# Layer 0's pair inputs for two of eight chunks, selected by TensorE instead of loaded through HBM

## The chip, the cores and the metric

The kernel runs on the 8 cores of one Trainium2 chip, 64 of 512 batch rows on each; the cores exchange nothing. The metric is the device time in microseconds of the slowest core.

## What is computed

39 embedding rows of 32 numbers are looked up per batch row; three layers multiply fields with fields or hidden rows, mix the products by a weight matrix and apply relu; sums over the 32 numbers go into a small dense tower.

```python
hidden = x                                       # B, 39, 32
for i in range(3):
    z = jnp.einsum('bmd,bnd->bmnd', x, hidden).reshape(B, -1, D)
    cur = jnp.einsum('bcd,co->bod', z, Ws[i]) + bs[i][None, :, None]
    cur = jax.nn.relu(cur)                       # 200 rows
    if i != 2:
        hidden, direct = cur[:, :100, :], cur[:, 100:, :]
    else:
        direct = cur
    finals.append(direct)
z = jnp.sum(jnp.concatenate(finals, axis=1), axis=-1)
h = jnp.maximum(jnp.concatenate([z, dense_ctx], axis=1) @ W_top1 + b_top1, 0.0)
h = jnp.maximum(h @ W_top2 + b_top2, 0.0)
y = h @ W_top3
```

## The kernel before

A core's 64 batch rows are 8 chunks of 8, each 256 columns wide (8 batch rows x 32 numbers). The work is a list of passes (layer, chunk): layer 0 of chunks 0 to 3 first, then layer 1 of a chunk and layer 0 of the chunk four ahead in turn, then layer 2 of all. A pass is cut into units of at most 7 tiles of products; units 0 and 1 are chunk 0 of layer 0, 2 and 3 chunk 1, 4 chunk 2, 5 chunk 3, and 6 to 10 are layer 1 of chunk 0.

Layer 0 is symmetric, so a field is multiplied only with the fields up to 19 places behind it: 117 rows (39 fields x 3 turns) and 7 tiles of partners. The two triangles of W0 are added on VectorE ahead of it (`fold`, L546). All weights are split into a float32r part and a rest, as are the products: `make_products` (L584, VectorE) writes z, `make_hi` (L445, ScalarE) its rounded copy z_hi, `make_lo` (L598, VectorE) the rest z_lo, and `mix_unit` (L664, TensorE) multiplies z_hi with both weight parts (400 columns) and z_lo with one (200 columns) into a PSUM bank. At a pass's end `copy_mix` (L452, ScalarE) and `add_main` (L604, VectorE) add the halves, `turn` (L679, TensorE) transposes them, and `activate` (L456, ScalarE) applies bias and relu; `store_hidden` (L478, issued on ScalarE's queue) puts the hidden rows to HBM.

The inputs take this way. GpSimd gathers the rows of a chunk in three indirect DMAs (L423) into 104 partitions. SyncE's `store_x` writes them to x_rows in HBM (L303 for chunk 0, L288), with some rows repeated behind the 39 so that partners wrap. `load_pairs` reads x_own (L314, each field three times) and pairs (L322, the 7 partners of each row) into one of PAIR_SLOTS buffers. For layers 1 and 2 `load_grid` reads fields (L342) and hidden (L332) in three parts. Raw weights of layer 1 come in five pieces (`load_raw`, L263), and `split_hi` (L438, ScalarE) and `split_lo` (L551, VectorE) split piece n behind unit 4 + n.

Every engine runs its instructions in the order written; semaphores tie them. VectorE makes the products of unit k + 1 before z_lo of unit k, so it waits for a unit's inputs while the rest of the previous one is open:

```python
            for k in range(len(UNITS)):
                if k + 1 < len(UNITS):
                    make_products(k + 1)
                make_lo(k)
```

SyncE's queue is written out by hand for the opening (L363 to L388), and what stands behind a wait there waits too. ScalarE activates pass p three units behind its end: chunk 0 behind make_hi of unit 4, which needs the pairs of chunk 2. Layer 1 of chunk 0 begins with z<-fields of unit 6, which needs hidden and the first fields.

## Time and profile before

| what | us |
|---|---|
| median of 3 runs (lowest, highest) | 408.78 (408.23, 408.91) |
| the profiled execution | 408.38 |
| its span, first to last instruction, slowest core (7) | 406.6 |
| spans of the 8 cores | 401.2 to 406.6 |
| TensorE busy | 356.4 |
| VectorE busy | 342.9 |
| ScalarE busy | 217.6 |
| GpSimd busy | 26.4 |

Times within the profile are counted from the first instruction of the core. The profiled execution's own time is 1.8 us over its span, and 0.4 us under the median of the runs. PE is TensorE, PEld its weight load, DVE VectorE, ACT ScalarE, POOL GpSimd, SPq and ACTq the DMA issues of SyncE and ScalarE.

### The profile page before, as it was taken

To read this page: it belongs to the slowest core of one execution; us is meant where nothing else is said; L and a number is where in the kernel's file an instruction comes from. 1 tells how busy PE (TensorE), PEld (TensorE's weight loads), DVE (VectorE), ACT (ScalarE), POOL (GpSimd) and SP (SyncE) were. 2 spreads that over 40 slices of the span, in tenths; PEclk is the share of its full clock that TensorE was granted. 3 is DMA by queue.
4 is the path that set the end of the run, shared out by engine and by line. 5 is a ranking of instruction groups with operands and counts; after the bars stand their busy time and mean duration, and the time that the engine had idled before them with its cause. 6 is when DMAs were issued, how large, how long until landed. Compare 5 with 4: busy or idle time off the path is not lost.

```text
span 406.6 us, 5888 instructions; the slowest of 8 cores (401.2 to 406.6 us)
## 1 busy us (share of the span) xinstructions
PE 356.4 (88%) x2356; PEld 351.2 (86%) x2356; DVE 342.9 (84%) x234; ACT 217.6 (54%) x510; POOL 26.4 (7%) x29
## 2 busy tenths in 40 slices
PE   0066476999999999999998999999999999999982
PEld 0056366989999999999997999999999999999981
DVE  0236459999999999999999999999999999999720
ACT  1112526457375463847565646576765767576610
POOL 3776000000000000000000000000000000000000
PEclk9996966999999999999999999999999999999995
DMA  4359869898986709567756373988366472810000
GB/s 140 85 110 227 233 171 239 229 240 202 246 210 188 194 20 261 159 189 220 190 142 193 86 198 83 227 215 228 117 157 161 109 201 70 238 33 0 2 0 0
DMA packets 24067, 63.12 MB, mean 155 GB/s; under 512 B 7399, under 2 KB 12939, under 8 KB 23937
## 3 DMA queue, kind: packets, MB, share of 16 engines
q1 hardware_dynamic: 20725, 59.70, 55.7%
q10 hardware_dynamic: 2548, 2.74, 2.2%
q0 software_dynamic: 768, 0.32, 0.9%
q8 instruction: 18, 0.29, 0.4%
q14 instruction: 8, 0.07, 0.1%
HBM read 60.58 MB, written 2.17 MB: 154 GB/s over the span
## 4 chain that ended last, share of the span: by engine, by line
PE 65%; DVE 17%; DMA 8%; issue 3%; POOL 2%; SPq 1%; ACT 1%; DVEq 0%
PE mix L664 61%; DVE z L584 7%; DVE z_lo L598 6%; DVE w_split L551 3%; DMA pairs<-x_rows 2%; POOL gathered L423 2%; PE mix L679 2%; DMA hidden_rows<-activated 2%; DMA hidden<-hidden_rows 1%; DMA gathered<-table,table_rows 1%; DMA all_ids<-ids 1%; PE mix L710 1%; DVE copied L604 1%; SPq L288 1%; SPq L314 0%
## 5 line engine op out<-in xcount | busy, mean ns | idle before, releaser
L664 PE MATMUL mix<-w_split,z_hi 126*128 126x400 f32 (+2 forms) x1104 | 225.4, 354 | 26.3 <-ACT z_hi L445 24.1
L664 PEld LDWEIGHTS mix<-w_split,z_hi 126*128 126x128 f32 (+2 forms) x1104 | 201.2, 193 | 26.9 <-issue 24.1
L445 ACT ACTIVATE z_hi<-z 126x1792 fp32r<-126x1792 f32 (+5 forms) x91 | 136.9, 1505 | 114.8 <-DVE z L584 114.8
L598 DVE TENSOR_TENSOR z_lo<-z,z_hi 126x1792 fp32r<-126x1792 f32 (+5 forms) x91 | 161.0, 1770 | 0.3 <-ACT z_hi L445 0.3
L664 PEld LDWEIGHTS mix<-w_split,z_lo 126*128 126x128 f32 (+2 forms) x1104 | 139.6, 196 | 18.7 <-DVE z_lo L598 18.5
L664 PE MATMUL mix<-w_split,z_lo 126*128 126x200 f32 (+2 forms) x1104 | 141.5, 279 | 14.8 <-DVE z_lo L598 14.8
L584 DVE TENSOR_TENSOR z<-fields,hidden 126x1792 f32<-126x1792 f32 (+3 forms) x81 | 144.6, 1786 | 11.0 <-PE mix L664 5.4
L490 ACT ACTIVATE mix<-mix,bias 100x32 f32<-100x32 f32 x176 | 45.3, 260 | 0.0
L490 ACT ACTIVATION_READ_ACCUMULATOR mix<-mix,bias 100x1 f32 x176 | 36.8, 209 | 0.0
L584 DVE TENSOR_TENSOR z<-pairs,x_own 117x1792 f32<-117x1792 f32 (+2 forms) x10 | 16.4, 1650 | 23.1 <-DMA pairs<-x_rows 22.5
L452 ACT ACTIVATE copied<-mix 128x400 f32<-128x400 f32 x24 | 12.1, 505 | 43.8 <-PE mix L664 32.3
L423 POOL DMA_INDIRECT gathered<-table,table_rows x24 | 26.0, 1084 | 6.5 <-issue 6.2
L438 ACT ACTIVATE w_split<-w_raw 126x1400 fp32r<-126x1400 f32 (+4 forms) x12 | 13.9, 1155 | 11.0 <-DVE w_raw L546 5.8
L604 DVE TENSOR_TENSOR copied<-mix,copied 128x400 f32<-128x400 f32 x24 | 13.7, 569 | 5.1 <-ACT copied L452 5.1
L551 DVE TENSOR_TENSOR w_split<-w_raw,w_split 126x1400 fp32r<-126x1400 f32 (+4 forms) x12 | 16.2, 1349 | 1.7 <-ACT w_split L438 1.7
L679 PE MATMUL mix<-ident,copied 128*100 128x128 f32 x96 | 15.5, 286 | 0.8 <-DVE copied L604 0.8
L456 ACT ACTIVATE activated<-mix,bias 100x256 f32<-100x256 f32 (+1 forms) x26 | 11.0, 462 | 1.3 <-PE mix L679 1.3
L679 PEld LDWEIGHTS mix<-ident,copied 128*100 128x100 f32 x96 | 10.7, 134 | 0.9 <-DVE copied L604 0.9
L546 DVE TENSOR_TENSOR w_raw<-w_raw,mirror 117x800 f32<-117x800 f32 (+1 forms) x2 | 1.8, 884 | 8.7 <-DMA mirror<-w_mirror 8.7
L438 ACT ACT_TABLE_LOAD x1 | 1.3, 1283 | 4.4 <-issue 4.4
L592 DVE TENSOR_REDUCE mixed<-activated 100x8 f32<-100x256 f32 x8 | 3.3, 411 | 0.0
L710 PE MATMUL mix<-t,top 128*128 128x64 f32 x16 | 3.1, 375 | 0.0
(21 smaller groups left out, 16.5 us busy)
## 6 DMA issues: line engine op xcount, KB each, us to landing
fields<-x_rows SPq DMA_DIRECT2D x16, 882.0 KB
fields<-x_rows SPq DMA_DIRECT2D x16, 756.0 KB
fields<-x_rows SPq DMA_DIRECT2D x16, 640.0 KB, 11.6
pairs<-x_rows SPq DMA_DIRECT2D x6, 819.0 KB
hidden<-hidden_rows SPq DMA_DIRECT2D x16, 252.0 KB
w_raw<-w SPq DMA_DIRECT2D x4, 689.1 KB
w_raw<-w SPq DMA_DIRECT2D x4, 590.6 KB
hidden<-hidden_rows SPq DMA_DIRECT2D x16, 128.0 KB, 9.5
```

Source lines behind the costliest of these rows:

```text
L423: pool.indirect_dma_start(out=gathered[0:GATHER, c, q, :], out_offset=None, in_=table, in_offset=bass.IndirectOffsetOnAxis(ap=table_rows[0 ...
L438: act.activation(piece_half(n, HI), piece_raw(n), ACT.Copy).then_inc(w_hi_made[n], 1)
L445: act.activation(z_hi[k % Z_SLOTS][area(k)], z[k % Z_SLOTS][area(k)], ACT.Copy).then_inc(hi_made, 1)
L452: act.activation(copied[:], mix[p % BANK_SLOTS][:, :, 0:MIX], ACT.Copy).then_inc(passes_copied, 1)
L456: return act.activation(out, turned(p)[:, blocks, P * half:P * (half + 1)], ACT.Relu, bias=bias[0:HIDDEN, PASSES[p][0], half:half + 1])
L490: last = act.activation(place, place, ACT.Relu, bias=bias[0:HIDDEN, layer, half:half + 1], accum_out=mixed[0:HIDDEN, part, CHUNK_BATCH * c ...
L551: dve.tensor_tensor(piece_half(n, LO), piece_raw(n), piece_half(n, HI).bitcast(F32), ALU.subtract).then_inc(w_lo_made[n], 1)
L584: dve.tensor_tensor(z[k % Z_SLOTS][rows, tiles], many, one.unsqueeze(1).to_broadcast([rows.stop, tiles.stop, CHUNK]), ALU.mult).then_inc(p ...
L598: dve.tensor_tensor(z_lo[k % Z_SLOTS][area(k)], z[k % Z_SLOTS][area(k)], z_hi[k % Z_SLOTS][area(k)].bitcast(F32), ALU.subtract).then_inc(l ...
L604: dve.tensor_tensor(copied[:], mix[p % BANK_SLOTS][:, :, MIX:2 * MIX], copied[:], ALU.add).then_inc(totals_made, 1)
L664: mm = pe.matmul(place[:, b, 0:len(halves) * MIX], part[k % Z_SLOTS][rows, i, P * b:P * (b + 1)], w[layer][rows, halves[0]:halves[-1] + 1, ...
L679: last = pe.transpose(turned(p)[:, b, P * half:P * (half + 1)], copied[:, b, HIDDEN * half:HIDDEN * (half + 1)], ident[:])
```

## The change

For chunks 0 and 1, layer 0's inputs are no longer loaded from x_rows. The gathered rows are copied within SBUF into x_fed, 39 rows of 256 columns (`feed_x`, SyncE, three DMAs for a chunk). to_rows holds eight 0/1 matrices of 39 x 117, which VectorE writes once from pieces of the identity. `select` multiplies x_fed with one of them (TensorE, plain f32, 256 columns), which gives x_own or one tile of partners in 117 rows, in the two banks of top_mix in turn: one product for x_own, then pairs of tiles. ScalarE copies x_own to SBUF (`copy_own`); VectorE makes z straight from the bank, two tiles at a time, and so counts several products per unit (PRODUCTS). Five selections stand ahead of the first mixing, five between the mixings of units 0 and 1 (SELECTED_BEHIND).

Raw weights and the mirror are loaded in all 128 rows (the host pads W0's to 128), fold and split of W0's second half move behind the first products, layer 1's pieces are split behind units 2 to 6 instead of 4 to 8, SyncE's opening is written anew, x_rows of chunks 0 and 1 (needed for layers 1 and 2) are stored later, and PAIR_SLOTS is 4.

```diff
-PAIR_SLOTS = 5
+PAIR_SLOTS = 4
...
+FED = 2
+WRAPPED = FIELDS + TURNS * PARTNER_TILES - 1
+OWN_ROWS = -1
+def selections(k):
+    p, first, count = UNITS[k]
+    layer, c = PASSES[p]
+    if layer > 0 or c >= FED:
+        return []
+    own = [(OWN_ROWS, 1)] if first == 0 else []
+    return own + [(first + i, min(2, count - i)) for i in range(0, count, 2)]
+SELECTIONS = [(k, start, count) for k in range(END_UNIT[FED - 1]) for start, count in selections(k)]
+PRODUCTS_OF = [max(1, sum(start != OWN_ROWS for start, _ in selections(k))) for k in range(len(UNITS))]
+PRODUCTS = [sum(PRODUCTS_OF[:k + 1]) for k in range(len(UNITS))]
...
+SELECTED_BEHIND = {(0, 0): (5, 6), (0, 1): (7,), (1, 0): (8,), (1, 1): (9,)}
+FIRST_SELECTIONS = 5
...
-SPLIT_BEHIND = {4 + n: FIRST_PIECE[1] + n for n in range(LAYER_PIECES)}
+SPLIT_BEHIND = {2 + n: FIRST_PIECE[1] + n for n in range(LAYER_PIECES)}
...
-            source = (w0, w1, w2)[layer][rows_of(layer, first), first:first + count]
-            engine.dma_start(piece_raw(n), source).then_inc(raw_loaded[n], 16)
+            engine.dma_start(raw[layer][:, LO, first:first + count], (w0, w1, w2)[layer][:, first:first + count]
+                             ).then_inc(raw_loaded[n], 16)
...
-            engine.dma_start(mirror[0:PAIR_ROWS, first:first + count], w0_mirror[:, first:first + count]
+            engine.dma_start(mirror[:, first:first + count], w0_mirror[:, first:first + count]
...
+        def selection(n):
+            _, _, count = SELECTIONS[n]
+            return top_mix[0:PAIR_ROWS, n % 2, 0:count * CHUNK]
...
+            def feed_x(c):
+                for q in range(GATHERS):
+                    if c == 0:
+                        sp.wait_ge(gathered_first[q], 16)
+                    elif q == 0:
+                        sp.wait_ge(gathered_chunk[c], 16 * GATHERS)
+                    sp.dma_start(x_fed[c][GATHER_FIELDS * q:GATHER_FIELDS * (q + 1)].rearrange("f (b d) -> f b d", d=DIM),
+                                 gathered[0:GATHER, c, q]).then_inc(fed_loaded[c], 16)
...
+            for start, count in [(0, FIELDS), (FIELDS, WRAPPED - FIELDS)]:
+                sp.dma_start(wrapped[0:FIELDS, start:start + count], identity[0:FIELDS, 0:count]).then_inc(wrapped_loaded, 16)
+            feed_x(0)
             load_mirror(sp, W0_PIECES - 1)
+            load_raw(sp, FIRST_PIECE[1])
             store_x(0)
-            load_pairs(0)
+            feed_x(1)
+            load_raw(sp, FIRST_PIECE[1] + 1)
+            store_x(2)
+            load_raw(sp, FIRST_PIECE[1] + 2)
+            load_pairs(2)
+            store_x(3)
             store_x(1)
-            store_x(2)
-            load_pairs(1)
-            store_x(3)
-            load_pairs(2)
+            load_raw(sp, FIRST_PIECE[1] + 3)
+            load_pairs(3)
+            load_fields(0, 0, 0, UNIT, 0)
             store_x(4)
-            load_raw(sp, FIRST_PIECE[1])
-            load_pairs(3)
+            load_fields(0, 0, UNIT, FIELD_TILES[0] - UNIT, 1)
+            load_raw(sp, FIRST_PIECE[1] + 4)
             store_x(5)
-            load_fields(0, 0, 0, UNIT, 0)
-            store_x(6)
-            load_raw(sp, FIRST_PIECE[1] + 1)
-            store_x(7)
             wait_stored(0)
             load_hidden(0, 0, 0)
-            load_fields(0, 0, UNIT, FIELD_TILES[0] - UNIT, 1)
-            load_raw(sp, FIRST_PIECE[1] + 2)
-            load_raw(sp, FIRST_PIECE[1] + 3)
             load_hidden(0, 1, 2)
             load_fields(0, 1, 0, FIELD_TILES[1], 2)
-            load_raw(sp, FIRST_PIECE[1] + 4)
+            store_x(6)
+            store_x(7)
             sp.dma_start(mixed[HIDDEN:TOP1_ROWS], context_t).then_inc(context_loaded, 16)
...
+            def copy_own(c):
+                n = SELECTIONS.index((FIRST_UNIT[c], OWN_ROWS, 1))
+                act.wait_ge(rows_selected, n + 1)
+                act.activation(own_fed[c][0:PAIR_ROWS], selection(n), ACT.Copy).then_inc(own_copied, 1)
...
-            for n in range(W0_PIECES):
-                split_hi(n)
+            split_hi(0)
+            copy_own(0)
             for k in range(len(UNITS)):
                 make_hi(k)
+                if k < W0_PIECES - 1:
+                    split_hi(k + 1)
+                if k == END_UNIT[0] - 1:
+                    copy_own(1)
                 if k in SPLIT_BEHIND:
                     split_hi(SPLIT_BEHIND[k])
...
+                if selections(k):
+                    dve.wait_ge(own_copied, c + 1)
+                    for n, (unit, start, count) in enumerate(SELECTIONS):
+                        if unit == k and start != OWN_ROWS:
+                            dve.wait_ge(rows_selected, n + 1)
+                            dve.tensor_tensor(z[k % Z_SLOTS][rows, start - first:start - first + count],
+                                              selection(n).rearrange("p (i s) -> p i s", s=CHUNK),
+                                              own_fed[c][rows].unsqueeze(1).to_broadcast([rows.stop, count, CHUNK]),
+                                              ALU.mult).then_inc(products_made, 1)
+                    return
...
+            dve.wait_ge(wrapped_loaded, 16 * 2)
+            columns = wrapped[0:FIELDS, 0:1]
+            dve.tensor_copy(to_rows[0:FIELDS, 1 + OWN_ROWS].rearrange("p (f t) -> p f t", t=TURNS),
+                            wrapped[0:FIELDS, 0:FIELDS].unsqueeze(2).to_broadcast([FIELDS, FIELDS, TURNS])
+                            ).then_inc(to_rows_made, 1)
+            partners = bass.AP(tensor=columns.tensor, offset=columns.offset,
+                               ap=[columns.ap[0], [1, PARTNER_TILES], [1, FIELDS], [PARTNER_TILES, TURNS]])
+            dve.tensor_copy(to_rows[0:FIELDS, 1:].rearrange("p i (f t) -> p i f t", t=TURNS), partners
+                            ).then_inc(to_rows_made, 1)
+            fold(0)
+            split_lo(0)
             make_products(0)
+            fold(1)
             for k in range(len(UNITS)):
                 if k + 1 < len(UNITS):
                     make_products(k + 1)
                 make_lo(k)
+                if k == 0:
+                    split_lo(1)
...
+            def select(n):
+                k, start, count = SELECTIONS[n]
+                c = PASSES[UNITS[k][0]][1]
+                if k == FIRST_UNIT[c] and start == OWN_ROWS:
+                    pe.wait_ge(fed_loaded[c], 16 * GATHERS)
+                if n >= 2:
+                    reader, read, _ = SELECTIONS[n - 2]
+                    if read == OWN_ROWS:
+                        pe.wait_ge(own_copied, PASSES[UNITS[reader][0]][1] + 1)
+                    else:
+                        pe.wait_ge(products_made, sum(start != OWN_ROWS for _, start, _ in SELECTIONS[:n - 1]))
+                for i in range(count):
+                    mm = pe.matmul(selection(n)[:, CHUNK * i:CHUNK * (i + 1)], to_rows[0:FIELDS, 1 + start + i],
+                                   x_fed[c][0:FIELDS], start=True, stop=True)
+                mm.then_inc(rows_selected, 1)
+            def select_behind(k, part):
+                for n in SELECTED_BEHIND.get((k, part), ()):
+                    select(n)
...
+                    if n > 0:
+                        select_behind(k, 0)
...
+                select_behind(k, 1)
...
+            pe.wait_ge(to_rows_made, 2)
+            for n in range(FIRST_SELECTIONS):
+                select(n)
```

SyncE's queue, from its first instruction until it sends for the pairs of chunk 1. Before (x_own0 and pairs0 are chunk 0's):

```order
L363 DMA all_ids<-ids 104x27
L267 DMA mirror<-w0_mirror 117x600
L303 DMA x_rows<-gathered 104x2x32 x2
L288 DMA x_rows<-gathered 104x32
L314 DMA x_own0<-x_rows 117x1x256
L322 DMA pairs0<-x_rows 117x1x1024
L322 DMA pairs0<-x_rows 117x1x768
L288 DMA x_rows<-gathered 104x3x32
L288 DMA x_rows<-gathered 104x2x32
L288 DMA x_rows<-gathered 104x3x32
L288 DMA x_rows<-gathered 104x2x32
L314 DMA x_own1<-x_rows 117x1x256
```

With the change, until the pairs of chunk 2, which now go into pairs0:

```order
L332 DMA x_fed0<-gathered 13x8x32 x3
L301 DMA mirror<-w0_mirror 128x600
L296 DMA w1_raw<-w1 128x1400
L339 DMA x_rows<-gathered 104x3x32
L339 DMA x_rows<-gathered 104x32
L332 DMA x_fed1<-gathered 13x8x32 x3
L296 DMA w1_raw<-w1 128x1200
L339 DMA x_rows<-gathered 104x3x32
L339 DMA x_rows<-gathered 104x2x32
L296 DMA w1_raw<-w1 128x1400
L359 DMA x_own0<-x_rows 117x1x256
L364 DMA pairs0<-x_rows 117x1x1792
```

The two pair loads of chunks 0 and 1 are gone, and three pieces of raw w1 stand ahead of the pairs of chunk 2, where there were none.

VectorE at the start of layer 1, from the split ahead of z<-fields of unit 6 on (w1_split is layer 1's split weights). Before:

```order
L551 TENSOR_TENSOR w1_split<-w1_raw,w1_split 126x1400
L584 TENSOR_TENSOR z0<-fields0,hidden0 126x1792
L598 TENSOR_TENSOR z_lo2<-z2,z_hi2 117x1792
L604 TENSOR_TENSOR copied<-mix2,copied 128x400
L592 TENSOR_REDUCE mixed<-activated0 100x8
L551 TENSOR_TENSOR w1_split<-w1_raw,w1_split 126x1200
L584 TENSOR_TENSOR z1<-fields0,hidden0 126x1536
L598 TENSOR_TENSOR z_lo0<-z0,z_hi0 126x1792
L604 TENSOR_TENSOR copied<-mix0,copied 128x400
L551 TENSOR_TENSOR w1_split<-w1_raw,w1_split 126x1400
```

With the change:

```order
L606 TENSOR_TENSOR w1_split<-w1_raw,w1_split 126x1400
L648 TENSOR_TENSOR z0<-fields0,hidden0 126x1792
L662 TENSOR_TENSOR z_lo2<-z2,z_hi2 117x1792
L668 TENSOR_TENSOR copied<-mix2,copied 128x400
L656 TENSOR_REDUCE mixed<-activated0 100x8
L606 TENSOR_TENSOR w1_split<-w1_raw,w1_split 126x1200
L648 TENSOR_TENSOR z1<-fields0,hidden0 126x1536
L662 TENSOR_TENSOR z_lo0<-z0,z_hi0 126x1792
L668 TENSOR_TENSOR copied<-mix0,copied 128x400
L606 TENSOR_TENSOR w1_split<-w1_raw,w1_split 128x1000
```

The rows read alike, but the split ahead of z<-fields is the first of five before and the third with the change: behind it stand four splits before (1200, 1400, 1200, 1000), and two now (1200, 1000).

## Rows read from the trace of the kernel before

**Rows 1.** Windows: stretch, length, busy us of PE, PEld, DVE, ACT, POOL; clock, DMA share, GB/s

```profile
30.00:40.00 10.00, 6.38 (x26) 6.02 (x25) 5.46 (x6) 2.29 (x3) 6.70 (x6) 0.67 0.96 231
...
220.00:260.00 40.00, 39.02 (x264) 38.33 (x263) 40.00 (x26) 23.22 (x49) 0.00 (x0) 1.00 0.56 155
...
300.00:340.00 40.00, 40.00 (x275) 40.00 (x275) 38.43 (x25) 26.81 (x85) 0.00 (x0) 1.00 0.54 144
```

**Rows 2.** Cores: span and granted clock of three of the eight

```profile
core 0: 402.6 us, clock 0.965
...
core 3: 401.2 us, clock 0.961
...
core 7: 406.6 us, clock 0.961
```

**Rows 3.** Timeline of VectorE, the first product of layer 1 on core 0, then core 3

```profile
51.86 2.03 DVE L584 TENSOR_TENSOR z<-fields,hidden 126x1792 f32<-126x1792 f32 x1 [3.88 <-DMA hidden<-hidden_rows]
...
52.37 2.02 DVE L584 TENSOR_TENSOR z<-fields,hidden 126x1792 f32<-126x1792 f32 x1 [2.50 <-DMA hidden<-hidden_rows]
```

**Rows 4.** Waits, 0 to 80 us: total us, times, longest

```profile
DVE z L584 <- DMA pairs<-x_rows: 22.5, 4, 7.8
```

**Rows 5.** Timeline of core 7's engines: start, us, [idle before, and who ended it]

```profile
8.71 0.99 DVE L546 TENSOR_TENSOR w_raw<-w_raw,mirror 117x800 f32<-117x800 f32 x1 [8.71 <-DMA mirror<-w_mirror]
...
24.12 3.00 PE L664 MATMUL mix<-w_split,z_hi 117*128 117x400 f32 x8 [24.12 <-ACT z_hi L445]
...
31.99 1.23 DVE L584 TENSOR_TENSOR z<-pairs,x_own 117x1024 f32<-117x1024 f32 x1 [6.73 <-DMA pairs<-x_rows]
...
36.31 0.57 DVE L604 TENSOR_TENSOR copied<-mix,copied 128x400 f32<-128x400 f32 x1 [0.22 <-ACT copied L452]
...
39.22 2.03 DVE L584 TENSOR_TENSOR z<-pairs,x_own 117x1792 f32<-117x1792 f32 x1 [2.33 <-DMA pairs<-x_rows]
...
45.03 0.29 ACTq L478 DMA_DIRECT2D hidden_rows<-activated  x1
...
58.38 2.03 DVE L584 TENSOR_TENSOR z<-fields,hidden 126x1792 f32<-126x1792 f32 x1 [4.69 <-DMA hidden<-hidden_rows]
...
63.06 1.40 DVE L551 TENSOR_TENSOR w_split<-w_raw,w_split 126x1200 fp32r<-126x1200 f32 x1
...
64.98 1.37 ACT L438 ACTIVATE w_split<-w_raw 126x1400 fp32r<-126x1400 f32 x1 [2.85 <-DMA w_raw<-w]
...
67.13 4.56 PE L664 MATMUL mix<-w_split,z_hi 126*128 126x400 f32 x14 [2.13 <-ACT activated L456]
...
68.47 1.60 DVE L551 TENSOR_TENSOR w_split<-w_raw,w_split 126x1400 fp32r<-126x1400 f32 x1
```

**Rows 6.** Timeline of SyncE's DMA issues: start, us spent on issuing and waiting between

```profile
12.23 0.31 SPq L288 DMA_DIRECT2D x_rows<-gathered  x1
14.10 0.96 SPq L314 DMA_DIRECT2D x_own<-x_rows  x1
...
16.79 7.39 SPq L288 DMA_DIRECT2D x_rows<-gathered  x4
...
29.19 0.79 SPq L322 DMA_DIRECT2D pairs<-x_rows  x1
...
52.52 0.82 SPq L332 DMA_DIRECT2D hidden<-hidden_rows  x1
```

**Rows 7.** Timeline of TensorE's f32 products of 64 columns, in the dense tower

```profile
392.85 1.08 PE L686 MATMUL top_mix<-mixed,top 104*128 104x64 f32 x8 [0.30 <-DVE mixed L633]
...
394.66 3.09 PE L710 MATMUL mix<-t,top 128*128 128x64 f32 x16
```

**Rows 8.** Windows of 2 us in the opening, columns as in rows 1

```profile
52.00:54.00 2.00, 2.00 (x11) 2.00 (x11) 1.69 (x2) 0.15 (x1) 0.00 (x0) 0.50 0.17 45
...
58.00:60.00 2.00, 1.14 (x7) 0.81 (x5) 1.62 (x1) 0.00 (x0) 0.00 (x0) 1.00 0.87 268
```

**Rows 9.** Chain that ended last, where it passes from VectorE to TensorE

```profile
87.15 5.68 PE mix L664 x38
```

More of the change, by code:

```diff
@@ L126 @@
 TURNED_AFTER = 3
+FED = 2
[11 more added lines that the diff above has]
+PRODUCTS = [sum(PRODUCTS_OF[:k + 1]) for k in range(len(UNITS))]
+assert all(PASSES[p] == (0, p) for p in range(FED)) and FED >= 2
+SELECTED_BEHIND = {(0, 0): (5, 6), (0, 1): (7,), (1, 0): (8,), (1, 1): (9,)}
+FIRST_SELECTIONS = 5
+assert FED == 2 and END_UNIT[0] == 2 and len(SELECTIONS) == 2 * FIRST_SELECTIONS
 LO, HI = 0, 1
@@ L184, in tower @@
             mirror = sb(place, "mirror", [P, PARTNER_TILES, MIX])
+            x_fed = [sb(place, f"x_fed{c}", [P, CHUNK]) for c in range(FED)]
+            own_fed = [sb(place, f"own_fed{c}", [P, CHUNK]) for c in range(FED)]
+            wrapped = sb(place, "wrapped", [P, WRAPPED])
+            to_rows = sb(place, "to_rows", [P, 1 + PARTNER_TILES, PAIR_ROWS])
         with ExitStack() as place:
@@ L226, in tower @@
         w_lo_made = [sem(f"w_lo_made{n}") for n in range(len(PIECES))]
-        pairs_loaded = [[sem(f"pairs_loaded{s}_{part}") for part in range(2)] for s in range(PAIR_SLOTS)]
+        pairs_loaded = [sem(f"pairs_loaded{s}") for s in range(PAIR_SLOTS)]
+        wrapped_loaded, fed_loaded = sem("wrapped_loaded"), [sem(f"fed_loaded{c}") for c in range(FED)]
+        to_rows_made, rows_selected, own_copied = sem("to_rows_made"), sem("rows_selected"), sem("own_copied")
         grid_loaded = [[sem(f"grid_loaded{s}_{part}") for part in range(3)] for s in range(GRID_SLOTS)]
@@ L289, in store @@
                                  gathered[0:GATHER, c, first:first + count]).then_inc(x_stored[c], 16)
-                if c > 0:
+                if c == 0:
+                    for q in range(GATHERS):
+                        sp.wait_ge(gathered_first[q], 16)
+                else:
                     sp.wait_ge(gathered_chunk[c], 16 * GATHERS)
-                    store(0, GATHERS, 0)
+                store(0, GATHERS, 0)
+                if c >= FED:
                     store(0, REPEATED_GATHERS, FIELDS)
-                    return
@@ L296, in store_x @@
-                for q in range(GATHERS):
-                    sp.wait_ge(gathered_first[q], 16)
-                    if q < REPEATED_GATHERS:
-                        first = x_rows[c, q * GATHER_FIELDS, :]
-                        rows = bass.AP(tensor=first.tensor, offset=first.offset,
-                                       ap=[[DIM, GATHER], [FIELDS * CHUNK, 2], [1, DIM]])
-                        sp.dma_start(rows, gathered[0:GATHER, c, q:q + 1].to_broadcast([GATHER, 2, DIM])
-                                     ).then_inc(x_stored[c], 16)
-                    else:
-                        store(q, 1, q * GATHER_FIELDS)
+                else:
+                    store(0, 1, FIELDS)
@@ L314, in load_pairs @@
                 sp.dma_start(x_own[slot][0:PAIR_ROWS],
                              x_rows[c, 0:FIELDS, :].unsqueeze(1).to_broadcast([FIELDS, TURNS, CHUNK])
-                             ).then_inc(pairs_loaded[slot][0], 16)
-                for part, (start, count) in enumerate(units_of(p)):
-                    first = x_rows[c, start:start + count, :]
-                    partners = bass.AP(tensor=first.tensor, offset=first.offset,
-                                       ap=[[CHUNK, FIELDS], [PARTNER_TILES * CHUNK, TURNS], [1, count * CHUNK]])
-                    sp.dma_start(pairs[slot][0:PAIR_ROWS, start:start + count].rearrange("p i s -> p (i s)"), partners
-                                 ).then_inc(pairs_loaded[slot][part], 16)
+                             ).then_inc(pairs_loaded[slot], 16)
@@ L734, in lay_out @@
     raw = given("L0_rec_W0").reshape(FIELDS, FIELDS, MIX)
-    w0 = np.zeros((FIELDS, TURNS, PARTNER_TILES, MIX), raw.dtype)
-    w0_mirror = np.zeros_like(w0)
+    w0_rows, mirror_rows = (np.zeros((P, PARTNER_TILES, MIX), raw.dtype) for _ in range(2))
+    w0, w0_mirror = (a[:PAIR_ROWS].reshape(FIELDS, TURNS, PARTNER_TILES, MIX) for a in (w0_rows, mirror_rows))
     m = np.arange(FIELDS)
@@ L743, in lay_out @@
             w0_mirror[:, turn, tile] = raw[partner, m]
[L744 removed]
+    shared["w0"], shared["w0_mirror"] = w0_rows, mirror_rows
     for layer in (1, 2):
```

36 lines of the change are left out of this document (20 added, 16 removed).

## The prediction

> **What bounds the kernel now.** I read the windows of the page first: which engine is full, and when. From 220 to 260 us VectorE is busy for all 40.00 us and TensorE for 39.02; from 300 to 340 TensorE for all 40.00 and VectorE for 38.43 [rows 1]. From some 65 us on one of the two is always full, so nothing waits there that could be removed, and this change adds or removes nothing there. From 30 to 40 us it is another picture: TensorE 6.38, VectorE 5.46, the DMA engines 0.96 busy at 231 GB/s [rows 1]. The opening is bound by what arrives.
>
> Next the cores against each other. Core 0 starts its first layer-1 product (z<-fields) at 51.86 us and has a span of 402.6; core 3 starts it at 52.37 and ends at 401.2; core 7 starts it at 58.38 and ends at 406.6 [rows 2, 3, 5]. From that product to the end they need 350.7, 348.8 and 348.2 us. So the time is the moment of that product plus a nearly fixed rest, and I call the moment T. What moves T on the slowest core moves the result one for one.
>
> Then the waits up to 80 us: VectorE stands 22.5 us for pairs<-x_rows, in four waits [rows 4]. The timeline gives the chain that sets T [rows 5]: the pairs of chunk 2 let VectorE start at 39.22; products, z_hi, a weight split and the activation of chunk 0 take until 45.03, when hidden_rows is stored (5.8 us); SyncE sends for it at 52.52 (7.5 us, the store among other transfers) [rows 6]; it is there at 58.38 (5.9 us). The ten microseconds before 39.22 are one load: SyncE sent for those pairs at 29.19 [rows 6].
>
> **The change part by part.**
>
> *Chunks 0 and 1.* Removed are two stores' second halves, two x_own and four pair loads (2 x 936 KB), and with them the way through HBM. SyncE can send the third gather on at 12.23; the wait for a store of such rows, which begins there, ends at 14.10 [rows 6]. I take the same 1.9 us for the copy into x_fed, so PE starts to select at 14.1. Added are 16 f32 products of 256 columns. No such shape is in the trace. The nearest f32 products have 64 columns; the trace shows two instructions for each (16 for 8 products into t2_mix), at 1.08/8 = 135 ns per instruction at the full clock and 3.09/16 = 193 ns a little later [rows 7]. If columns cost nothing, a product is 2 x 0.135 = 0.27 us; if its time grows with them, 4 x 2 x 0.193 = 1.54 us. The first z_hi products, 400 columns in one instruction, take 375 ns each (8 in 3.00) [rows 5], which makes 2 x 256/400 x 0.375 = 0.48 us for two instructions. I take 0.9 us while the engine is slow, between that and 1.54, and half of it later. The clock rises again once the engine has worked: from 52 to 54 us it is busy throughout and granted 0.50, the 1.2 GHz level, and from 58 to 60 it has 1.00, 2.4 GHz [rows 8].
>
> The Trainium skill (FP8 and Floating Point Precision, TensorE Precision Notes) has true FP32 as four passes through the array; as an estimate that is 4 x 256 columns at the 0.94 ns that z_hi shows, 0.96 us a product, or 15.4 us for all 16 at the slow clock. By itself that rule speaks against selecting in f32. Two instructions per product agree with more than one pass; whether there are four no row shows, and the sum goes by 0.9.
>
> Eight products stand ahead of the first mixing: 14.1 + 7.2 = 21.3 us, against 24.12 now [rows 5]. The other eight follow between the mixings of units 0 and 1, in TensorE's idle time (6.38 busy of 10 [rows 1]). A product made from PSUM takes 0.57 us for 400 columns [rows 5], so 0.7 for 512; VectorE makes six of these and two of 256, about 5 us where four instructions took 4.4. ScalarE's two copies (about 0.5 us each) lie under TensorE's next pair. The two copies that make to_rows and the two small identity loads come before the fold at 8.71, ahead of which VectorE is idle [rows 5]; fold and split of the second half go behind the first products. I cost all of these at nothing as long as the pairs of chunk 2 come last: VectorE then has them done at about 34, see the rivals.
>
> *Pairs of chunk 2.* Their place in SyncE's queue moves up past both loads of chunks 0 and 1, but behind three pieces of raw w1. SyncE's wait for the gathers of chunk 2 ended at about 23.3: its four stores took 7.39 us from 16.79, most of it waiting [rows 6]. The gathers don't move, so from there: two stores, 0.9; a raw piece, 1.0; the wait for the store, about 1.5; x_own, 0.8: the pairs are sent for at 27.5, 1.7 us earlier. Ahead of them in transfer now stand the third raw piece, 717 KB, own and pairs, 936 KB, together 1.65 MB. From 31.99 to 39.22 the same kind of mix moved half of pairs 1, one store, own and pairs 2, 1.35 MB at 188 GB/s [rows 5]; the window has 231 GB/s [rows 1]. Between 8.8 and 7.2 us from about 26: 33.2 to 34.8. I take **34.5, 4.7 us earlier**.
>
> *From there to T.* The steps on the engines stay: 5.8 us, so the store goes out at 40.3. It competes with pairs 3, both fields loads and the last raw pieces as it does now: 7.5 us, 47.8. The hidden load is then behind fields part 1, raw piece 4 and store 5 in its queue: by bytes (some 3.3 MB from 37 us at 188 to 231 GB/s) that queue is empty between 51 and 55. Bounds for the arrival: 49.5, if store and load each find free engines (2 us less for each than now), and 56, if they are behind all of it. I take 47.8 + 5.9 = 53.7, rounded to **T = 54.0, 4.4 us earlier**.
>
> *After T.* Layer 1's raw weights arrive earlier, and their splits move forward (see VectorE's order with the change). Of the five, four now stand behind T, and two will: those of 1200 and 1400 elements, 1.40 and 1.60 us [rows 5], have gone into idle time. VectorE has no gap from T until 87.15, where the chain passes to TensorE [rows 5, 9], so this is **3.0 us** more. TensorE's side agrees: it starts unit 6 only at 67.13, behind an activation that ScalarE makes late because it waited 2.85 us for a raw piece [rows 5]. With the raw weights there, it is T + 2.0 + 1.8 + 1.0 + 0.8 = 59.6 (product, z_hi, split of 1000, activation): 7.5 us earlier.
>
> *Raw weights in 128 rows.* 11 or 2 more rows of zeros or padding, up to 9% more bytes: 0.3 us at worst on a 700 KB piece at 231 GB/s; in favour nothing that a row here prices. Taken at nothing. The Trainium skill (DMA: Bandwidth & Descriptors, Why a DMA increments its semaphore by 16 and not by 1) has the number of engines of a transfer as the largest up to 16 that divides the outer sizes: 13 for 117 rows, 14 for 126, 16 for 128. As an estimate the five w1 pieces, 2.9 MB or 12.8 us at 231 GB/s, would then need 1.5 us less, and T with them. No row names an engine, so the trace can't confirm it. *PAIR_SLOTS* 5 to 4: the first reuse is chunk 6's, for which chunk 2's products are long made; nothing.
>
> **Sum.** 4.4 + 3.0 = 7.4 us: span 406.6 to 399.2, the profiled execution 408.38 to 401.0. The median of the runs lies 0.4 higher, so I predict **401.4 us**; with the bounds of T (49.5 to 56) this case reaches from 397 to 403.4.
>
> **The rivals.**
> 1. *The store and the load of hidden_rows find free engines*, T = 49.5 or below: 401.4 - 4.5 = 397, or 395 with the raw weights faster too. For it: between 52 and 54 us the DMA engines are only 0.17 busy [rows 8], so there is slack to be used. Against it: even on those idle engines the load took 5.9 us. Chance 0.16.
> 2. *TensorE becomes the bound of the opening, and the kernel is slower.* If a product costs 1.54 us at the slow clock and the clock doesn't rise, 16 take 24.6 us; and the mixing of units 0 to 2 among and behind them some 13 more (3.00 for the first of its six steps [rows 5]), so chunk 0 is turned only at 14.1 + 24.6 + 13 = 52, some 12 us later than now; even if half of that is taken back, T is 64.4 and the result 408.8 + 6.0 - 3.0 = 411.8. At 0.9 us throughout, never halved, VectorE gets to chunk 2's products at about 41 and the result is 408.8 + 1.6 - 3.0 = 407.4. It decides from chunk 2's products at 42.2 on: there the loss eats the 3.0 us. Gathers that come later behind raw pieces of w1 would do the same by the same point. Against: the rise of the clock within some six microseconds of work [rows 8]. Chance 0.18, half of it slower.
> 3. *The head start is given back*: T moves, but a later load (pairs 4, the fields of chunk 1, stored behind the hidden load now) makes VectorE wait, and the result is within a microsecond of 408. Against: between T and 87 us the chain holds no transfer now, and every one of those loads is sent for earlier too. Chance 0.08, of which 0.05 within 0.2%.
>
> My forecast has the remaining 0.58. A measurement of this kernel tells a change from none at about 0.2% (0.8 us). The range for 8 in 10 takes in the first rival's near part and the milder case of the second: 396 to 407.5. Faster: 0.58 + 0.16 + 0.09 + 0.01 = 0.84; within 0.2%: 0.06; slower: 0.10.
>
> **What would show it.** Right: the first selection at about 14 us, each product 0.9 us at first; z_hi's first mixing near 21; z<-pairs of chunk 2 at 33 to 35 with VectorE waiting for the load; z<-fields at 54 on the slowest core; no wait for w_raw behind it; unit 6 mixing near 60. Wrong: VectorE idle behind TensorE at chunk 0 or 1 and z<-pairs without a wait for DMA (rival 2), T moved by 4 us and the end not (rival 3), or a rest from T to the end far from 345 us.

## The result and the profile after

The changed kernel takes 411.65 us (median of 11 runs, 408.72 to 417.75), the kernel before on the same chip 408.91 (11 runs). The ratio is 1.0055, 95% interval 1.0033 to 1.0076: **slower by 0.55%**, where 401.4 us was predicted, with a range up to 407.5. For the ratio one slow execution of each kernel is left out, 451.93 us before and 417.75 after, and that last one is the profiled one. Its slowest cores are 2 and 3, so I read core 7, on the other die (cores 4 to 7), beside the core 7 of [rows 2, 5], and come back to cores 0 to 3 below.

The cores of the changed kernel: span and granted clock.

```profile
core 0: 403.5 us, clock 0.987
core 1: 405.4 us, clock 0.987
core 2: 415.7 us, clock 0.980
core 3: 414.4 us, clock 0.944
...
core 7: 404.7 us, clock 0.974
```

TensorE's timeline on core 7 of the changed kernel: start, busy us, line, out<-in, instructions. L735 are the selections, L763 the mixing.

```profile
14.37 7.14 PE L735 MATMUL top_mix<-x_fed,to_rows 39*117 39x256 f32 x16 [14.37 <-DMA x_fed<-gathered]
21.44 3.03 PE L763 MATMUL mix<-w_split,z_hi 117*128 117x400 f32 x8
24.40 2.91 PE L735 MATMUL top_mix<-x_fed,to_rows 39*117 39x256 f32 x6
27.24 2.03 PE L763 MATMUL mix<-w_split,z_lo 117*128 117x200 f32 x8
29.20 2.05 PE L735 MATMUL top_mix<-x_fed,to_rows 39*117 39x256 f32 x4
31.18 2.37 PE L763 MATMUL mix<-w_split,z_hi 117*128 117x400 f32 x6
33.48 2.05 PE L735 MATMUL top_mix<-x_fed,to_rows 39*117 39x256 f32 x4
35.46 1.60 PE L763 MATMUL mix<-w_split,z_lo 117*128 117x200 f32 x6
36.99 1.20 PE L735 MATMUL top_mix<-x_fed,to_rows 39*117 39x256 f32 x2
38.12 3.03 PE L763 MATMUL mix<-w_split,z_hi 117*128 117x400 f32 x8
```

None of these rows has an idle time behind the first: TensorE works from 14.37 to beyond 41 us without a pause, where it was busy for 6.38 us of ten before [rows 1]. Two instructions are one product: 7.14/8 = 0.89 us for the first eight, and 0.97 to 1.20 for those behind them. The sum of the five rows of L735 is 15.35 us for 16 products. By the rule of the Trainium skill (FP8 and Floating Point Precision, TensorE Precision Notes) that the prediction weighed, four passes, it is 15.4 as an estimate at the slow rate: by that, the trace agrees.

VectorE on the same core (timeline, idle before and its releaser in brackets), and the issue and the store that bound its steps:

```profile
27.42 0.69 DVE L634 TENSOR_TENSOR z<-top_mix,own_fed 117x512 f32<-117x512 f32 x1 [3.62 <-PE top_mix L735]
...
38.23 0.42 DVE L634 TENSOR_TENSOR z<-top_mix,own_fed 117x256 f32<-117x256 f32 x1 [1.87 <-PE top_mix L735]
...
40.18 1.61 DVE L606 TENSOR_TENSOR w_split<-w_raw,w_split 126x1400 fp32r<-126x1400 f32 x1
41.71 2.02 DVE L648 TENSOR_TENSOR z<-pairs,x_own 117x1792 f32<-117x1792 f32 x1
...
59.11 2.02 DVE L648 TENSOR_TENSOR z<-fields,hidden 126x1792 f32<-126x1792 f32 x1 [5.52 <-DMA hidden<-hidden_rows]
```

```profile
30.15 0.81 SPq L364 DMA_DIRECT2D pairs<-x_rows  x1
...
47.48 0.32 ACTq L529 DMA_DIRECT2D hidden_rows<-activated  x1
...
55.30 1.47 SPq L374 DMA_DIRECT2D hidden<-hidden_rows  x2
```

```profile
DVE z L634 <- PE top_mix L735: 18.5, 7, 5.6
...
DVE z L648 <- DMA pairs<-x_rows: 1.7, 1, 1.7
```

The last fence is the view of waits up to 80 us. The 22.5 us for pairs<-x_rows [rows 4] have become 1.7, and 18.5 us for TensorE stand in their place. The product of chunk 2 begins at 41.71 (39.22 before) with no wait for a transfer: the pairs were sent for at 30.15 and are there, but VectorE isn't. From it to the store 5.8 us, to the load 7.8, to T 3.8 (5.8, 7.5 and 5.9 before). T is 59.11 (58.38 before), and the rest to the end 404.7 - 59.1 = 345.6, against 348.2, so core 7 is 1.9 us faster than before. Core 7 had the latest T before. The four cores of its die together say more: T was 51.4 to 58.4 us before (mean 54.6) and is 57.5 to 59.1 now (mean 57.9), the rest was 349.1 in the mean and is 345.4. On this die the loss ahead of T eats nearly all of the gain behind it.

The slowest core is one of the other die, cores 0 to 3: in all of the ten other executions too, with a mean span of 406.2 us there and of 402.9 on cores 4 to 7. On core 0 of the changed kernel VectorE, then TensorE and GpSimd (`remote`: the profile names no instruction of this core that ended the wait):

```profile
40.53 0.69 DVE L634 TENSOR_TENSOR z<-top_mix,own_fed 117x512 f32<-117x512 f32 x1 [12.82 <-remote]
...
48.39 2.02 DVE L648 TENSOR_TENSOR z<-pairs,x_own 117x1792 f32<-117x1792 f32 x1
```

```profile
27.75 2.05 PE L735 MATMUL top_mix<-x_fed,to_rows 39*117 39x256 f32 x4
...
42.14 1.60 PE L763 MATMUL mix<-w_split,z_lo 117*128 117x200 f32 x6 [8.06 <-DVE z_lo L662]
...
35.72 0.98 POOL L469 DMA_INDIRECT gathered<-table,table_rows  x1 [0.30 <-issue]
```

The selection for VectorE's product ran at 27.75 to 29.80 us; VectorE starts at 40.53. The semaphore's own record says the same: TensorE's signal comes in 10.7 us after the selection's end. All four cores of this die have such late signals, the four of the other die none. On core 3 ScalarE gets x_own of chunk 1 at 44.04, 20.1 us after its selection (23.25 to 23.94), on core 2 at 45.52, 17.7 after it; that is what makes these two the slowest, with T at 68.5 and 69.6 and 346 us behind it. In every kernel below, too, the late signals are on one die alone, but not always on all of its cores. The kernel before has them as well, on fewer steps. ScalarE on core 3 of the changed kernel, then TensorE and ScalarE on core 1 of the kernel before:

```profile
44.04 0.38 ACT L496 ACTIVATE own_fed<-top_mix 117x256 f32<-117x256 f32 x1 [18.70 <-remote]
```

```profile
30.21 1.60 PE L664 MATMUL mix<-w_split,z_lo 117*128 117x200 f32 x6 [2.95 <-issue]
...
41.48 0.50 ACT L452 ACTIVATE copied<-mix 128x400 f32<-128x400 f32 x1 [11.10 <-remote]
```

In the kernel before ScalarE waits 11.10 us for products of chunk 0 that ended at 31.8.

### The profile page after: what moved, and what is told of

Read it like the earlier page. It is cut to its first block, busy times and chain, and to the rows that moved or that the text cites. A ratio compares the mean times of both kernels' runs of the same rounds, so it can differ in the third digit from the quotient of the medians.

```text
span 415.7 us, 5968 instructions; the slowest of 8 cores (402.1 to 415.7 us)
## 1 busy us (share of the span) xinstructions
PE 369.6 (89%) x2388; PEld 357.2 (86%) x2388; DVE 344.5 (83%) x240; ACT 218.4 (53%) x512; POOL 26.6 (6%) x29
## 4 chain that ended last, share of the span: by engine, by line
PE 69%; DVE 15%; issue 5%; DMA 4%; another core or an unknown queue 3%; ACT 1%; POOL 1%; DVEq 0%
PE mix L763 64%; DVE z L648 6%; DVE z_lo L662 5%; DVE w_split L606 2%; PE mix L779 2%; PE top_mix L735 2%; DMA all_ids<-ids 1%; DMA gathered<-table,table_rows 1%; DMA hidden<-hidden_rows 1%; PE mix L813 1%; DVE copied L668 1%; DMA x_fed<-gathered 1%; POOL gathered L469 1%; ACT w_split L484 0%
## 5 line engine op out<-in xcount | busy, mean ns | idle before, releaser
L763 PE MATMUL mix<-w_split,z_hi 126*128 126x400 f32 (+2 forms) x1104 | 224.8, 353 | 0.0
L763 PEld LDWEIGHTS mix<-w_split,z_hi 126*128 126x128 f32 (+2 forms) x1104 | 200.0, 192 | 2.2 <-issue 2.0
L763 PEld LDWEIGHTS mix<-w_split,z_lo 126*128 126x128 f32 (+2 forms) x1104 | 137.4, 193 | 11.4 <-DVE z_lo L662 9.8
L763 PE MATMUL mix<-w_split,z_lo 126*128 126x200 f32 (+2 forms) x1104 | 139.7, 276 | 6.1 <-DVE z_lo L662 6.1
L735 PE MATMUL top_mix<-x_fed,to_rows 39*117 39x256 f32 x32 | 15.7, 653 | 30.7 <-DMA x_fed<-gathered 16.2
L735 PEld LDWEIGHTS top_mix<-x_fed,to_rows 39*117 39x117 f32 x32 | 9.1, 305 | 35.0 <-issue 22.7
L634 DVE TENSOR_TENSOR z<-top_mix,own_fed 117x512 f32<-117x512 f32 (+1 forms) x8 | 5.0, 625 | 35.7 <-issue 12.4
L648 DVE TENSOR_TENSOR z<-pairs,x_own 117x1792 f32<-117x1792 f32 x6 | 12.1, 2020 | 0.6 <-PE mix L763 0.6
(27 smaller groups left out, 28.7 us busy)
```

The costliest lines, as they stand in the source:

```text
L648: dve.tensor_tensor(z[k % Z_SLOTS][rows, tiles], many, one.unsqueeze(1).to_broadcast([rows.stop, tiles.stop, CHUNK]), ALU.mult).then_inc(p ...
L735: mm = pe.matmul(selection(n)[:, CHUNK * i:CHUNK * (i + 1)], to_rows[0:FIELDS, 1 + start + i], x_fed[c][0:FIELDS], start=True, stop=True)
L763: mm = pe.matmul(place[:, b, 0:len(halves) * MIX], part[k % Z_SLOTS][rows, i, P * b:P * (b + 1)], w[layer][rows, halves[0]:halves[-1] + 1, ...
```

## The experiments

Every one is a change to the kernel after, if nothing else is said. "z2" is the start of VectorE's product for chunk 2, T that of the first product of layer 1; a "late die" is the one on which TensorE's signals come over 3 us late. z2, T and the rest behind T are read from one profiled execution of each kernel, eight cores each. Ratios are to the kernel before on the same chip, with 95% intervals.

**Are the rows of the raw weights the cause?** e1_rows loads them in 117 or 126 rows again; e5_rows_alone is the kernel before with loads of 128 rows.

```
-  engine.dma_start(raw[layer][:, LO, first:first + count], (w0, w1, w2)[layer][:, first:first + count]
...
+  source = (w0, w1, w2)[layer][rows_of(layer, first), first:first + count]
+  engine.dma_start(piece_raw(n), source).then_inc(raw_loaded[n], 16)
```

> The change with its raw weights and mirror loaded in 117 and 126 rows again, all else kept. Theory A (TensorE bounds the opening: 16 f32 products at 0.85 to 0.9 us and the mixing at the slow clock): nothing changes, the products of chunk 2 begin at 41 to 42 us on the cores of die 1, the ratio to the kernel before stays at 1.003 to 1.008. Theory B (128-row loads crowd out other transfers or signals, die 0 above all): die 0 loses its 3 to 5 us over die 1, ratio 0.99 to 1.00.

> The kernel before with raw weights and mirror loaded in 128 rows, and nothing else. The sum took this at nothing: ratio 0.998 to 1.002. By the rule that 128 rows spread over 16 engines where 117 and 126 use 13 and 14 it would be 0.995 to 0.998. If loads on all engines hold up TensorE's signals or the gathers, over 1.003.

e1_rows: 410.48 us, ratio 1.0071 (1.0040 to 1.0102); z2 40.2 to 41.7 on the die without late signals. e5_rows_alone: 406.03 us, ratio 0.9982 (0.9959 to 1.0005). The slowdown isn't theirs; what they give is at most some tenths of a per cent, and neither interval tells it from nothing.

**Is it the time of the selections?** e10_double makes every selection twice, into the same place.

```
-  for i in range(count):
+  for i in list(range(count)) * 2:
```

> The change with every f32 selection made twice into the same place (the second overwrites the first with the same values): 16 products, about 14 us of TensorE at the slow clock, more. Theory A (TensorE's chain sets the products of chunk 2): they start at 52 to 56 us on undisturbed cores instead of 41, T about 65 instead of 57, ratio 1.02 to 1.03. Theory B (transfers and late signals set it): less than 4 us move, ratio under 1.012.

417.66 us, ratio 1.0283 (1.0221 to 1.0345). Core 0, TensorE's first rows and VectorE's z2 and T:

```profile
12.75 13.97 PE L735 MATMUL top_mix<-x_fed,to_rows 39*117 39x256 f32 x32 [12.75 <-DMA x_fed<-gathered]
26.65 3.03 PE L763 MATMUL mix<-w_split,z_hi 117*128 117x400 f32 x8
...
53.74 2.02 DVE L648 TENSOR_TENSOR z<-pairs,x_own 117x1792 f32<-117x1792 f32 x1
...
64.80 2.03 DVE L648 TENSOR_TENSOR z<-fields,hidden 126x1792 f32<-126x1792 f32 x1 [0.98 <-DMA hidden<-hidden_rows]
```

z2 moves by 12 to 13 us, T by 6 to 7: with the opening this late the other transfers are done, and T follows z2 at 11 us instead of 17. So TensorE's work ahead of chunk 2 sets z2, nearly one for one (some 14 us were added), and the end for half of that.

**Does the clock make them slow?** e3_dummies puts 14 products of 128x128 by the identity in front.

```
+  pe.wait_ge(small_loaded, 16 * 3)
+  for _ in range(14):
+      pe.matmul(mix[2][:, 0, 0:P], ident[:], ident[:], start=True, stop=True)
```

> The change with 14 f32 products of 128 rows and 128 columns, whose result nobody reads, on TensorE ahead of the first selection, from about 7 to 14 us. If the clock is what makes the opening long (theory A, first half), the selections then run at 0.43 us each at least for some microseconds and the products of chunk 2 start 5 us earlier, ratio 0.99. If 39-row f32 products don't hold the clock up, the first ones are fast at most and chunk 2 starts at 39 to 42 us, ratio 1.00 to 1.006.

408.25 us, ratio 1.0054 (1.0018 to 1.0089). Core 0, timeline and then windows (PE, PEld, DVE, ACT, POOL busy; granted clock, DMA share, GB/s):

```profile
13.55 3.96 PE L735 MATMUL top_mix<-x_fed,to_rows 39*117 39x256 f32 x16
17.93 1.70 PE L763 MATMUL mix<-w_split,z_hi 117*128 117x400 f32 x8 [0.42 <-ACT z_hi L491]
...
26.40 2.05 PE L735 MATMUL top_mix<-x_fed,to_rows 39*117 39x256 f32 x4
```

```profile
13.00:17.00 4.00, 4.00 (x21) 3.01 (x20) 1.69 (x3) 0.65 (x2) 3.08 (x4) 1.00 0.96 253
24.00:34.00 10.00, 10.00 (x30) 7.13 (x28) 2.94 (x4) 2.32 (x2) 7.56 (x9) 0.50 0.74 212
```

At 1.00 the first eight take 3.96 us, 0.49 each. From 19.6 to 22.1 TensorE stands idle, and at 22.7 us the clock falls to 0.50. It stays there until 39.8, while TensorE is busy throughout, with selections and the mixings between them up to 35.4 and mixings behind, and four instructions take 2.05 again. Those are the 2.05 us of the changed kernel, whose own clock column reads 1.00 there: durations are the better witness. The 3 us won ahead of the first mixing are mostly used up, as TensorE now waits 2.50 us for chunk 1's x_fed, to 22.1, and z2 is 38.5 to 40.6 on cores 0 to 3.

**Cheaper selections.** e4_packed splits x_fed into two float32r halves, one in rows 0 to 38 and one in rows 64 to 102, under a to_rows that holds the selection twice: one pass of 103 rows adds both.

```
-  mm = pe.matmul(selection(n)[:, CHUNK * i:CHUNK * (i + 1)], to_rows[0:FIELDS, 1 + start + i],
-                 x_fed[c][0:FIELDS], start=True, stop=True)
+  mm = pe.matmul(selection(n)[:, CHUNK * i:CHUNK * (i + 1)], to_rows[0:64 + FIELDS, 1 + start + i],
+                 x_two[c][0:64 + FIELDS], start=True, stop=True)
```

> The change with every selection made of one float32r product instead of two f32 instructions: x_fed is split into a rounded part (rows 0 to 38) and the rest (rows 64 to 102), the 0/1 matrices stand twice, the sum over rows adds the parts. Theory A: a product falls from 0.87 to about 0.26 us at the slow clock, some 10 us of TensorE's time leave the opening; the first mixing begins near 18.5 us instead of 21.4, the products of chunk 2 then wait for their pairs at 33 to 36 us instead of starting at 41.7, and the ratio is 0.982 to 0.99. Theory B (transfers bound it anyway): products of chunk 2 not before 40 us, ratio 1.00 to 1.006.

> The same kernel as e4_packed, for a run on the same chip as e11. Theory (the packed selections make chunk 2's products early; TensorE's signals are late on one die): cores of an undisturbed die have z of chunk 2 at 30 to 33 us and T at 50 to 53, cores of the other die z of chunk 2 at 40 to 47; ratio 0.995 +- 0.003. Rival (the late signals belonged to that one chip): all eight cores at 30 to 33 us, ratio 0.983.

406.52 us, ratio 0.9952 (0.9922 to 0.9983), and on another chip (e12_packed_again) 404.95, 0.9964 (0.9928 to 1.0000). TensorE's rows, then VectorE's z2, on core 0 of e4_packed; and VectorE on core 5, of the late die:

```profile
13.57 3.13 PE L756 MATMUL top_mix<-x_two,to_rows 103*117 103x256 f32 x8 [13.57 <-DVE x_two L682]
17.32 3.01 PE L784 MATMUL mix<-w_split,z_hi 117*128 117x400 f32 x8 [0.62 <-ACT z_hi L493]
...
24.81 1.63 PE L784 MATMUL mix<-w_split,z_hi 117*128 117x400 f32 x8
...
30.39 2.02 DVE L657 TENSOR_TENSOR z<-pairs,x_own 117x1792 f32<-117x1792 f32 x1 [1.82 <-DMA pairs<-x_rows]
```

```profile
28.02 0.69 DVE L643 TENSOR_TENSOR z<-top_mix,own_fed 117x512 f32<-117x512 f32 x1 [7.16 <-remote]
39.68 0.69 DVE L643 TENSOR_TENSOR z<-top_mix,own_fed 117x512 f32<-117x512 f32 x1 [10.97 <-remote]
```

A product costs 0.39 us, z2 comes at 30.4 to 33.1 on cores 0 to 4, on the first four of them behind a wait for its pairs, T is 49.9 to 53.2 and the spans 393 to 398: on these cores the prediction's z2, T and span (34.5, 54.0, 399) come true and more. Cores 5 to 7 have z2 at 44.8 to 46.7 and spans to 406.0, and a kernel is as fast as its slowest core. The clock is another, too: eight products of z_hi take 3.01 us at 17.32 and 1.63 at 24.81, and core 0 is granted 1.00 from 21.1 to 31.4 us, where the changed kernel's durations are those of 0.50 until 41. So the selections of 103 rows were followed by a rise within the opening, those of 39 rows, in the changed kernel and in e3_dummies, were not; whether their rows or their duration makes the difference no run tells.

**Less of the change, and its steps moved.** e6_one_chunk selects chunk 0 alone (FED = 1, chunk 1 through HBM as before). e2_late_splits makes layer 1's weight splits two units later (4 + n for 2 + n). e9_order is e4_packed with the second part of the fields, the last raw piece and store 5 behind the hidden load. e11_w1_late is e4_packed with three raw pieces behind the pairs of chunk 3 and the late splits.

> The change with FED = 1: only chunk 0 is selected, chunk 1 comes by x_rows and pairs as before, sent for right behind the first raw piece of w1. Theory A: eight products, 7 us of TensorE, leave; chunk 1's pairs land at 27 to 30 us; chunk 2's products start at 37 to 40 us, ratio 0.99 to 1.00. Theory B: 936 KB more are loaded in the opening, T gets later by 4 us, ratio 1.01 or more.

> The change with layer 1's weights split behind units 4 to 8 again, as before. The step on the splits says that two of them (1.40 and 1.61 us) go back behind the first layer-1 product: the rest from that product to the end is 348 to 349 us instead of 345.5, TensorE's first layer-1 mixing is later, ratio 1.008 to 1.014. If the splits were worth nothing the ratio stays near 1.0055.

> e4_packed with SyncE's order changed once more: the second fields load, the last raw piece and the store of chunk 5 stand behind the load of hidden_rows instead of ahead of it. In e4_packed the undisturbed cores wait 6 to 10 us for the store of hidden_rows and 4 to 8 more for its load, behind those transfers. If T hangs on that queue, it comes 3 to 5 us earlier there (46 to 49 us instead of 50 to 53) and the slowest core, where TensorE's signals are late, gains less: ratio 0.985 to 0.995. If the transfers only change places, T stays at 50 to 53 and the ratio at 0.995.

> e4 with three pieces of raw w1 (2.1 MB) sent for behind the pairs of chunk 3 instead of ahead of those of chunk 2, and layer 1's splits two units later. Theory A (TensorE's signals come late because transfers fill the opening): no signal over 3 us late on any core, z of chunk 2 at 27 to 32 us on all eight cores; T 48 to 52, the 3 us for the splits come back, result 401 to 403, ratio 0.985 to 0.990. Theory B (they are late whatever is in transfer): one die keeps z of chunk 2 at 40 to 47 us, T 55 to 60, with 3 us more behind T the result is 408 to 410, ratio 1.003 to 1.007.

e6_one_chunk: 412.37 us, 1.0129 (1.0086 to 1.0173). With half the selections z2 is 35.8 to 40.0 on cores 0 to 4, but T 56.6 to 62.4: the hidden chain from z2 takes 21 to 24 us, with 936 KB more in transfer. z2 is as theory A had it, the time as theory B.

e2_late_splits: 411.50 us, 1.0114 (1.0065 to 1.0162); the rest behind T is 346.3 to 349.4 us (mean 347.7) instead of 343.8 to 346.1 (mean 345.2), so the early splits are worth 2.4 us there. But on the die without late signals z2 is earlier as well, 38.2 to 39.8 instead of 40.5 to 42.3, since no split of 1400 elements stands ahead of it, and T is 54.4 to 56.6 instead of 57.5 to 59.1: what the early splits give behind T they take ahead of it, and the mean span of that die is 403.0 us in three executions, against 402.9. The interval of the ratio overlaps that of the changed kernel, so whether the early splits help at all isn't shown.

e9_order: 407.15 us, 1.0007 (0.9976 to 1.0037); T falls to 45.6 to 46.3 on three cores, and on them up to 349.4 us follow; ScalarE waits 4.5 to 5.1 us on cores 2 and 6 for the raw piece sent for late; the slowest, core 7, has z2 at 43.6 behind late signals. The ratio is above both forecasts.

e11_w1_late: 413.33 us, 1.0161 (1.0109 to 1.0212); z2 is 43.3 to 46.3 on cores 5 to 7 in spite of 2.1 MB less in transfer ahead of the pairs, so the late signals don't come from those. VectorE waits 11.5 to 15.2 us for hidden on six cores; the raw pieces are now sent for between the pairs of chunk 3 and it, which is the likely reason. This ratio, too, is above both forecasts.

**What ends with the late signals?** In all these kernels the longest ones end soon after the last of the core's 24 gathers: on core 0 of the changed kernel the gather ends at 36.7 and the signal is there at 40.5. On most cores with late signals it is 1.9 to 4.7 us, on cores 2 and 3 of the changed kernel 6.3 and 7.5, and on a few cores the last late signal is in before the last gather. e13_packed_held (from e4_packed) and e16_after_held (from the changed kernel) hold the last six back.

```
   for c in range(CHUNKS):
+      if c == 6:
+          pool.wait_ge(hidden_stored[0], 16)
       gather(c)
```

> e4 with GpSimd's last six gathers (chunks 6 and 7) held back until hidden_rows of chunk 0 is stored. In the kernels so far TensorE's late signals came in 2.5 to 4.5 us after the core's last gather (35.6 and 39.7, 36.4 and 40.3, 36.5 and 40.8 us). Theory A (they are late as long as GpSimd issues gathers): the eighteenth gather ends near 28 to 31 us, late signals come in by 34, z of chunk 2 at 30 to 37 on all eight cores, T 48 to 54, result 400 to 403, ratio 0.982 to 0.988. Theory B (they are late until some 40 us, whatever GpSimd does): z of chunk 2 stays at 44 to 47 us on one die, ratio 0.993 to 0.998.

> The changed kernel with the same six gathers held back. Theory A: no core has z of chunk 2 later than 43 us (TensorE's own work sets it), T 56 to 59 on all cores, result 405 to 407, ratio 0.995 to 1.000. Theory B: one die keeps z of chunk 2 at 45 to 58 us, T 57 to 69, ratio 1.004 to 1.008. In both TensorE's selections stay at 0.9 to 1.0 us a product, and behind T 344 to 347 us follow.

e16_after_held, core 5 of the late die, GpSimd's eighteenth gather and VectorE:

```profile
27.73 0.98 POOL L469 DMA_INDIRECT gathered<-table,table_rows  x1 [0.27 <-issue]
50.45 1.64 POOL L469 DMA_INDIRECT gathered<-table,table_rows  x1 [21.73 <-DMA hidden_rows<-activated]
```

```profile
32.17 1.29 DVE L636 TENSOR_TENSOR z<-top_mix,own_fed 117x512 f32<-117x512 f32 x2 [9.88 <-remote]
...
41.15 2.02 DVE L650 TENSOR_TENSOR z<-pairs,x_own 117x1792 f32<-117x1792 f32 x1
```

The gather ends at 28.7, the signal is there at 32.2, and z2 is 40.5 to 43.5 on all eight cores, where the changed kernel has 48.4 to 58.5 on four. In e13_packed_held it is 31.8 to 38.8 (44.8 to 46.7 on three before). As to where they end, theory A stands, except that z2 is up to 38.8 and not up to 37. That gathers alone make signals late does not follow: while the six held-back gathers run, from some 47 to 68 us, no wait for TensorE on the late die is longer than 2.9 us in e16_after_held and 3.4 in e13_packed_held, and the other die has the same 2.9 and 3.4. The times moved little: 410.39 us, ratio 1.0047 (1.0015 to 1.0079), and 405.89, 0.9942 (0.9913 to 0.9972). Both missed theory A's forecast and lie where theory B had them. In e16_after_held T is 53.5 to 59.5, and cores 0 and 3 need 350 us behind it: the stores of chunks 6 and 7 now lie among the loads of layer 1, and VectorE waits again, on core 3 0.43 us for pairs at 80.51 and 2.95 for hidden at 86.89. The mean spans of the two dies, 406.2 and 402.9 us in the changed kernel, are 403.4 and 403.6 here: the gap between the dies is gone, but not the slowdown.

## Why the prediction was wrong

*Chunks 0 and 1.* The first selection at 14.37 (14.1 was said), 0.89 us for each of the first eight (0.9), the first mixing at 21.44 (21.3): right. **The step that failed is "half of it later"**, together with costing TensorE's part at nothing. The later selections take 0.97 to 1.20 us, 8.2 in all where 3.6 were meant, and the idle time that was to hold them was 3.6 us of ten [rows 1]; with the mixings between them they fill TensorE from 14.4 to 41. The two rows at 52 and 58 us [rows 8] were taken for a rule that work brings the clock back; e3_dummies shows 17 us at 0.50 with TensorE always busy. And even at half the price the mixings had to be added up: the four ahead of the last selection take 9.0 us, and VectorE reaches z2 3.5 us behind that selection, so 21.3 + 3.6 + 9.0 + 3.5 = 37.4, already later than 34.5. The prediction did such a sum for its rival and not for its forecast. Theory and size are tested: twice the selections put z2 12 to 13 us later (e10_double), and selections at 0.39 us bring it to 30.4 to 33.1 (e4_packed).

*Pairs of chunk 2.* Sent for at 30.15, not 27.5, and in time for TensorE's 41; where the selections are cheap (e4_packed) they land at 30.4 to 33.1, 1 to 4 us earlier than the 34.5 said. The chain of transfers was sized too long rather than too short, and it isn't what binds.

*From there to T.* 5.8, 7.8 and 3.8 us against 5.8, 7.5 and 5.9: two right, the last 2.1 us shorter. T is 59.1 instead of 54.0, less than the 7.2 us that z2 is off; in e10_double, too, T moves less than z2 (7 us and 13). The prediction read one core: on cores 0 to 3 of the kernel before VectorE had no wait for the pairs of chunk 2, so their load set T only on the other die.

*After T.* 345.6 us, 345.2 were predicted, and e2_late_splits gives 2.4 of the 3.0 us back. But "have gone into idle time" missed as well: with TensorE late, VectorE has none ahead of z2, and the split of 1400 elements stands right in front of it (40.18 to 41.71 us). In e2_late_splits T is 2.5 us earlier in the mean without it (55.4 and 57.9 us on the die without late signals), as much as the late splits cost behind T.

*Raw weights in 128 rows.* They were taken at nothing, and 0.9982 (0.9959 to 1.0005) was measured. The Trainium skill's rule (DMA: Bandwidth & Descriptors, Why a DMA increments its semaphore by 16 and not by 1) was worth 1.5 us as an estimate; the interval holds that and also nothing.

*The rivals.* The second, in its milder case, is what happened on the die without late signals: 0.9 us and more throughout, z2 at 41, and 407.4 us was said. Core 7's span of 404.7 is about 406.8 as a time, with the 2.05 us that lie around a span in this kernel. The median of 411.65 is above that, and the cores that set it have something no rival had: late signals from TensorE. How much of the difference is theirs isn't shown, as e16_after_held ends the longest of them and still takes 410.39 us, with new waits behind T. They were to be seen in the trace before, on ScalarE of cores 1 and 3 and on VectorE of core 3, and I read core 7 alone for the opening. That the change made them cost more is argued, not tested: it puts ten hand-overs from selections into the opening (eight to VectorE, two to ScalarE), five of them from 23 us on, where before VectorE made these products from what DMA had brought.

## What to carry to other kernels

Work moved to an engine that is idle in the opening must be added up there with all that stands around it, at the price of the first row seen, not at a faster one hoped for; f32 selections at 0.9 us, with the mixings between them, filled 27 us of the opening, and the same selections in one float32r pass, at 0.39 us, beat the kernel before by 0.4 to 0.5%. Read the chain on every core ahead of an edit, or on one core of each die: here a hand-over between engines cost 10 us on some cores of one die. And each transfer that was moved back in the queue came back as a wait elsewhere (e9_order, e11_w1_late), as did work moved ahead on an engine that had just become the late one.
